# Loads issued ahead of use, dt tables made later, and fewer history columns in a state-space layer

**Trace summary.** The page is one execution under the profiler, slowest core; times in us unless marked ns, Lnnn a source line. Parts: engine busy times, 40 slices in busy tenths (PEclk is TensorE's granted clock), DMA queues, the critical chain, the costliest instruction groups (busy, mean ns, idle before and its releaser), DMA issues.

```text
span 4029.8 us, 56463 instructions; the slowest of 8 cores (3986.2 to 4029.8 us)
## 1 busy us (share of the span) xinstructions
PE 3712.6 (92%) x22330; PEld 1964.6 (49%) x22330; DVE 1750.3 (43%) x3581; ACT 1012.3 (25%) x1215; POOL 151.9 (4%) x228
## 2 busy tenths in 40 slices
PE   5577799999999999999999999999999999999999
PEld 4344445555555555555555555544444444444444
DVE  5334446667666666666666666640000010010011
ACT  4222233433333333333333333330000000000000
POOL 0000000000000000000000000000000000000000
PEclk9788899999999999999999999999999999999999
DMA  8544445655555555555555555567644765555552
GB/s 236 123 111 110 118 114 138 138 144 144 143 144 144 143 144 144 143 144 137 139 137 143 145 139 143 141 132 171 138 94 86 191 145 115 127 130 115 129 126 67
DMA packets 154354, 545.50 MB, mean 135 GB/s; under 512 B 16946, under 2 KB 49730, under 8 KB 116706
## 3 DMA queue, kind: packets, MB, share of 16 engines
q0 software_dynamic: 30832, 255.43, 34.4%
q1 hardware_dynamic: 114034, 277.96, 20.6%
q10 hardware_dynamic: 9216, 8.39, 0.7%
HBM read 726.79 MB, written 69.73 MB: 198 GB/s over the span
## 4 chain that ended last, share of the span: by engine, by line
PE 60%; DVE 18%; DMA 8%; issue 7%; ACT 5%; SPq 1%; DVEq 0%; ACTq 0%
PE bank L319 35%; PE bank L1131 22%; DVE cacc L501 6%; DMA nb<-scr_y 5%; DVE dd L871 4%; DMA xt<-x_oth 2%; ACT L505 2%; DVE cacc L498 1%; DVE bst L358 1%; DVE y L975 1%; DVE yg L980 1%; DVE xdec L889 1%; DMA xt<-x_win 1%; ACT hbc L431 1%; ACT sq L990 1%
## 5 line engine op out<-in xcount | busy, mean ns | idle before, releaser
L319 PE MATMUL bank<-xn,wr 128*128 128x512 bf16 (+2 forms) x13984 | 2664.5, 349 | 104.6 <-ACT hbc L431 95.0
L319 PEld LDWEIGHTS bank<-xn,wr 128*128 128x128 bf16 x13984 | 1366.4, 99 | 1253.7 <-issue 138.2
L1131 PE MATMUL bank<-nr,wo 128*128 128x512 bf16 x4096 | 886.0, 380 | 8.1 <-issue 8.1
L1131 PEld LDWEIGHTS bank<-nr,wo 128*128 128x128 bf16 x4096 | 401.1, 98 | 492.9 <-issue 11.2
L1144 DVE TENSOR_TENSOR tmpo<-bank,gl 128x512 f32<-128x512 f32 x64 | 44.3, 692 | 1156.1 <-PE bank L1131 1156.0
L501 DVE SCALAR_TENSOR_TENSOR cacc<-hbc,convw_sb,cacc 128x1056 f32<-128x1056 f32 (+2 forms) x240 | 320.4, 1335 | 25.4 <-DVE cacc L501 0.5
L924 DVE SCALAR_TENSOR_TENSOR stt<-stt,eal,bank 128x64 f32<-128x64 f32 x896 | 211.7, 277 | 48.5 <-DVE stt L924 1.8
L871 DVE TENSOR_SCALAR dd<-lbc,nacs 128x128 f32<-128x128 f32 x1024 | 206.4, 281 | 0.0
L73 POOL DMA_DIRECT2D wr<-w_in_s x145 | 109.0, 753 | 2452.9 <-PE bank L319 2431.0
L505 ACT ACT_TABLE_LOAD x72 | 92.4, 1283 | 378.3 <-DVE cacc L501 356.8
L1010 DVE SCALAR_TENSOR_TENSOR nb<-nb,nw_sb,rstd 128x1024 bf16<-128x1024 bf16 x64 | 82.2, 1285 | 233.6 <-DMA nb<-scr_y 217.0
(11 more groups left out here) (117 smaller groups left out, 1558.0 us busy)
## 6 DMA issues: line engine op xcount, KB each, us to landing
wr<-w_in_s POOLq DMA_DIRECT2D x145, 1024.0 KB, 9.4
lbc<-scr_acs SPq DMA_DIRECT2D x64, 1024.0 KB, 5.0
wo<-w_out_s POOLq DMA_DIRECT2D x32, 2048.0 KB, 15.8
wr<-w_ffn_s POOLq DMA_DIRECT2D x32, 1024.0 KB, 8.5
xt<-x_win SPq DMA_DIRECT2D x9, 2048.0 KB, 18.2
xt<-x_oth SPq DMA_DIRECT2D x8, 2048.0 KB, 10.1
gcb<-scr_G SPq DMA_DIRECT2D x64, 256.0 KB, 7.7
gcb<-scr_C SPq DMA_DIRECT2D x64, 256.0 KB, 7.8
```

The lines of the kernel that those rows point to most:

```text
L319: f = lambda e, k=k, last=last: e.matmul(pb[:, 0:n], wsb[:, k * 128:(k + 1) * 128], xn[:, k * W + c0:k * W + c0 + n], start=(k == 0), stop ...
L1131: f = lambda e, k=k: e.matmul(pb[:, :], wo[o % 3][:, k * 128:(k + 1) * 128], nrm(k, hf * 512, 512), start=(k == 0), stop=(k == 63), skip_g ...
```

**Old kernel.**

- times of three runs: 4299.4, 4192.8, 4032.6 us
- profiled execution, its time and the span of its slowest core: 4031.3 us, 4029.8 us
- TensorE busy: 3712.6 us (92%)
- VectorE busy: 1750.3 us (43%)
- ScalarE busy: 1012.3 us (25%)
- chain that ended last: PE 60%, DVE 18%, DMA 8%, issue 7%, ACT 5%

**Computes.**

```python
xn = _layernorm(x)                                  # x: 4 x 2048 x 4096
proj = xn @ in_proj_w.T                             # gate 8192 | hs 8192, B 1024, C 1024 | dt 128
hBC = silu(causal_conv4(hBC) + conv_b)              # depthwise, 4 taps
dt = softplus(dt + dt_bias); A_cs = cumsum(A * dt)  # in chunks of 128 tokens
Y_diag = ((C B^T) * exp(segsum(A_dt))) @ (hs * dt)
states = carried over the chunks, decayed by exp(A_cs)
y = Y_diag + C @ prev_states * exp(A_cs) + D * hs
xg = y * silu(gate)
xr = xg * rsqrt(mean(xg^2 over each of 8 groups of 1024) + EPS)
s = (xr * norm_weight) @ out_proj_w.T
q = mean of xn over tokens 611..2046; routing = softmax(q @ router_W.T + router_b)
g = silu(xn @ W.T + b + 2 * routed LoRA(xn))
out = x + s * g
```

**Modification.** The columns of history in front of the own 1024 tokens depend on the block: block 0 keeps all 128, block 1 has 80, block 2 has 64, blocks 3 to 7 have 48, and all later ones 24 (they had 32; blocks 0 to 7 had 128). B slabs 1 to 7 use the same counts. In the B and C stretch a tile of the other half is loaded 13 steps before its statistics instead of right before them, the first one ahead of the stretch; the convolutions of B0 and C0 come before the dt arithmetic, and the tables made from dt come at steps 9 to 17 instead of 1 to 6. `btst` and `gstg` get space of their own, G goes out in halves, and the order of the last first pieces is 1, 2, 0, with slab loads behind them. In the block loop `norm_load` is issued 12 steps before `side_norm` (6 in the last group).

```diff
+def look_back(b):
+    return (0, 48, 64, 80, 80, 80, 80, 80)[b] if b < 8 else 104
...
-        NEAR = [(96, 352), (448, 352), (800, 352)]
+        def ranges(c0):
+            n = [(W - c0 + 2 - j) // 3 for j in range(3)]
+            return [(c0, n[0]), (c0 + n[0], n[1]), (c0 + n[0] + n[1], n[2])]
...
-        for si in range(3):
+        for si in (1, 2, 0):
             first_piece(si, 2)
             first_take()
+        for _ in range(3):
+            load_slab()
...
+        b_tok = [conv(64, W, bf[:, :], hb_ev["B0"], ())]
+        c_tok = [conv(72, T, cf_[:, 0:T], hb_ev["C0"], (), 1, 3)]
         s = V.op(lambda e: e.scalar_tensor_tensor(dtmp[:, :], dtr[:, :], -1.0, dtr[:, :], ALU.mult, ALU.min),
                  dt_ev[-1], *own_ln)
...
-        put(1, tables, dtr, 128, dtT, False, dt_tok)
-        put(3, tables, acs, 128, nacs, True, acs_tok)
-        put(5, tables, dec, 0, decT, False, dec_tok)
-        put(6, window_flag)
-        put(7, b_tokens, 0)
-        put(9, g_products, 0)
+        put(2, b_tokens, 0)
+        put(5, g_products, 0)
+        put(9, tables, dtr, 128, dtT, False, dt_tok)
+        put(13, tables, acs, 128, nacs, True, acs_tok)
+        put(15, tables, dec, 0, decT, False, dec_tok)
+        put(17, window_flag)
...
-        for j in range(8):
-            put(10 + 18 * j, other_tile)
-            put(13 + 18 * j, other_norm)
-            put(20 + 18 * j, other_sum)
+        other_load()
+        put(6, other_stats)
+        put(9, other_norm)
+        put(14, other_sum)
+        for j in range(7):
+            put(22 + 20 * j, other_load)
+            put(35 + 20 * j, other_stats)
+            put(38 + 20 * j, other_norm)
+            put(43 + 20 * j, other_sum)
...
-            run(slab(THIRDS, take_hbc(THIRDS, "B%d" % g, 0)))
-            b_tok[0] = conv(64 + g, W, bf[:, :], hb_ev["B%d" % g], (bc["b_pe"],))
+            c0 = look_back(g)
+            run(slab(ranges(c0), take_hbc(ranges(c0), "B%d" % g, 0, 0)))
+            b_tok[0] = conv(64 + g, W - c0, bf[:, c0:W], hb_ev["B%d" % g], (bc["b_pe"],), 0, c0)
...
+        def norm_load(b):
+            i = b % 2
+            tk["nl%d" % i] = pnl[i].go(SY, nb[i][:, :], scr_y[b], tk["yg_st"][(b, 0)], tk["yg_st"][(b, 1)],
+                                       pns[i].now())
+
         def side_norm(b):
             i = b % 2
-            ld = pnl[i].go(SY, nb[i][:, :], scr_y[b], tk["yg_st"][(b, 0)], tk["yg_st"][(b, 1)], pns[i].now())
+            ld = tk["nl%d" % i]
...
+                put(s0 + gap * c + (4 if r < 7 else 10), norm_load, 8 * r + c)
                 put(s0 + gap * c + 16, side_norm, 8 * r + c)
```

More of the change, by code:

```diff
@@ L225, in build_nc @@
         xh = [at("xh0", HID, BF16, Z + 91680), at("xh1", HID, BF16, Z + 16384)]
-        dtr = at("dtr", W, F32, Z + 50720)
+        dtr = at("dtr", W, F32, Z + 54304)
         acs = at("acs", W, F32, Z + 79904)
@@ L234, in build_nc @@
         NR1 = 27
-        zer = at("zer", 512, F32, Z + 55328)
+        zer = at("zer", 128, F32, Z + 30208)
+        btst = at("btst", T, BF16, Z + 50720)
+        gstg = [at("gstg0", 512, BF16, Z + 52768), at("gstg1", 512, BF16, Z + 35360)]
         FZ = Z + 16384
@@ L295, in build_nc @@
         w_ld = []
-        w_free = []
+        w_free = {}
         group_free = [None, None]
@@ L303, in load_slab @@
                 return
-            w_ld.append(pw[i % 4].go(GP, wr[i % 4][:, :], slabs[i], w_free[i - 4] if i >= 4 else None))
+            w_ld.append(pw[i % 4].go(GP, wr[i % 4][:, :], slabs[i], w_free.get(i - 4)))
         for _ in range(3):
@@ L339, in slab @@
                 if ci == len(cols) - 1:
-                    w_free.append(tok)
+                    w_free[i] = tok
                     load_slab()
@@ L449, in first_piece @@
             if ci == 2:
-                w_free.append(tok)
-                load_slab()
+                w_free[si] = tok
             later.append((p, take, ci, pb, tok))
@@ L511, in build_nc @@
         bf, cf_ = hsT
-        btst, gstg = gsil
         own_ln = (xt_free[0], xt_free[1], xt_free[2])
-        s = A.op(lambda e: e.activation(acol_sb[:, :], alog_sb[:, :], AF.Exp), c_ld)
-        acol_tok = V.op(lambda e: e.tensor_scalar(acol_sb[:, :], acol_sb[:, :], -1.0, None, ALU.mult), s)
+        b_tok = [conv(64, W, bf[:, :], hb_ev["B0"], ())]
+        c_tok = [conv(72, T, cf_[:, 0:T], hb_ev["C0"], (), 1, 3)]
         s = V.op(lambda e: e.scalar_tensor_tensor(dtmp[:, :], dtr[:, :], -1.0, dtr[:, :], ALU.mult, ALU.min),
                  dt_ev[-1], *own_ln)
+        acol_tok = A.op(lambda e: e.activation(acol_sb[:, :], alog_sb[:, :], AF.Exp), c_ld)
         s = A.op(lambda e: e.activation(dtmp[:, :], dtmp[:, :], AF.Exp), s)
         dl = A.op(lambda e: e.activation(dtmp[:, :], dtmp[:, :], AF.Ln, bias=bone[:, 0:1]), s)
-        b_tok = [conv(64, W, bf[:, :], hb_ev["B0"], ())]
+        acol_tok = V.op(lambda e: e.tensor_scalar(acol_sb[:, :], acol_sb[:, :], -1.0, None, ALU.mult), acol_tok)
         s = V.op(lambda e: e.scalar_tensor_tensor(dtr[:, :], dtr[:, :], 0.0, dtmp[:, :], ALU.max, ALU.add), dl)
@@ L528, in build_nc @@
                 ALU.mult, ALU.add), s)
-        c_tok = [conv(72, T, cf_[:, 0:T], hb_ev["C0"], (), 1, 3)]
         pacs, pel, pz = port("acs"), port("el"), port("zero")
@@ L542, in build_nc @@
                         .broadcast_to((128, 1024)), el_st, *own_ln)
-        z_st = pz.go(SY, scr_n0.rearrange("n (j c) -> n j c", j=16),
-                     zer[:, :].rearrange("n (o c) -> n o c", o=1).broadcast_to((128, 16, 512)), c_v)
+        z_st = pz.go(SY, scr_n0.rearrange("n (j c) -> n j c", j=64),
+                     zer[:, :].rearrange("n (o c) -> n o c", o=1).broadcast_to((128, 64, 128)), c_v)
         tb_free = [None, None]
@@ L573, in window_flag @@
             fl["pe"] = tok
-        pBt, pGt, pCt = port("Bt"), port("Gt"), port("Ct")
-        bc = {"b": None, "g": None, "c": None, "bt": tr_free[0], "b_pe": None, "bt_pe": None}
+        pBt, pGt, pCt = port("Bt"), [port("Gt0"), port("Gt1")], port("Ct")
+        bc = {"b": None, "g0": None, "g1": None, "c": None, "bt": tr_free[0], "b_pe": None, "bt_pe": None}
         bc["c"] = pCt.go(SY, scr_C[0], cf_[:, 0:T], c_tok[0])
@@ L580, in build_nc, with other_load @@
         oth = list(range(8))
-        pending = []
-        def other_tile():
+        pending, loaded = [], []
+        def other_load():
             ti = oth.pop(0)
-            n = 10 + ti
             xb = ti % 2
@@ L588, in other_tile, with other_stats @@
                             *((fl["dt_pe"], fl["pe"], acs_st, eh_tok, el_tok) if xb == 1 else ()))
-            s = stats(n, xb, ld)
-            pending.append((n, xb, ld, s))
+            loaded.append((10 + ti, xb, ld))
+        def other_stats():
+            n, xb, ld = loaded.pop(0)
+            pending.append((n, xb, ld, stats(n, xb, ld)))
         def other_norm():
@@ L607, in b_tokens @@
                 tok = PE.op(f) if j == 7 else PE.mute(f)
-            bc["bt"] = V.op(lambda e: e.tensor_copy(btst[:, :], pbf), tok, bc["b"], fl["dt_pe"])
+            bc["bt"] = V.op(lambda e: e.tensor_copy(btst[:, :], pbf), tok, bc["b"])
             bc["b"] = pBt.go(SY, scr_B[g], btst[:, :], bc["bt"])
@@ L622, in g_products @@
                 g_free[hf] = V.op(lambda e, hf=hf, p=p: e.tensor_tensor(
-                    gstg[:, hf * 512:(hf + 1) * 512].rearrange("s (c l) -> s c l", c=4),
+                    gstg[hf][:, :].rearrange("s (c l) -> s c l", c=4),
                     bank[p][:, :].rearrange("s (c l) -> s c l", c=4),
                     cmask_sb[:, :].rearrange("s (o l) -> s o l", o=1).broadcast_to((128, 4, 128)),
-                    ALU.mult), tok, bc["g"], fl["dt_pe"])
+                    ALU.mult), tok, bc["g%d" % hf])
+                bc["g%d" % hf] = pGt[hf].go(SY, scr_G[g][:, hf * 512:(hf + 1) * 512], gstg[hf][:, :], g_free[hf])
             bc["b_pe"] = tok
-            bc["g"] = pGt.go(SY, scr_G[g], gstg[:, :], g_free[0], g_free[1])
         side = {}
@@ L652, in build_nc @@
                 put(s0 + 32, g_products, g)
-        for j in range(8):
-            put(10 + 18 * j, other_tile)
-            put(13 + 18 * j, other_norm)
-            put(20 + 18 * j, other_sum)
+        other_load()
[7 more added lines that the diff above has]
+            put(43 + 20 * j, other_sum)
         for g in range(1, 8):
-            u = g % 2
-            run(slab(THIRDS, take_hbc(THIRDS, "B%d" % g, 0)))
-            b_tok[0] = conv(64 + g, W, bf[:, :], hb_ev["B%d" % g], (bc["b_pe"],))
+            c0 = look_back(g)
+            run(slab(ranges(c0), take_hbc(ranges(c0), "B%d" % g, 0, 0)))
+            b_tok[0] = conv(64 + g, W - c0, bf[:, c0:W], hb_ev["B%d" % g], (bc["b_pe"],), 0, c0)
             run(slab(CTHIRDS, take_hbc(CTHIRDS, "C%d" % g, 1)))
@@ L664, in build_nc @@
         g_products(7)
-        bc_all = [bc["b"], bc["g"], bc["c"]]
+        bc_all = [bc["b"], bc["g0"], bc["g1"], bc["c"]]
         for left in sorted(side):
```

(13 more changed lines are left out.)

**Effect.** The kernel now needs 5.5% less time.

The changed kernel is faster: against the kernel before its time is 0.9445, with a 95% interval of 0.9321 to 0.9569. The profiled execution takes 3800.3 us (span 3798.7 us on the slowest core), beside 4031.3 us before. The median of its four runs, 4049.7 us, says little: in some executions of either kernel one die ran at a clock near 0.85, and those are left out of the ratio.

A forecast was written before the change was run, and what follows sets the result against it. The prediction took TensorE to be held in the block loop by VectorE's wait for the normalization's load. It summed 4031 - 160 (later blocks) - 7 (first eight blocks) - 100 (first stretch) = 3764 us, predicting 3765, range 3680 to 3900.

The forecast's parts named there:

- second term: First stretch, ahead of the blocks: tiles loaded 13 steps ahead, better clock and later dt save 100 us, other waits included.
- The step from VectorE's wait to TensorE's pace: Block loop: VectorE's 3.1 us load wait a block delays xdt, costing TensorE 2.1 us; loading 12 steps earlier nearly removes both.
- The loop term: Block loop: 31 us a block instead of 33.9, saving 160 us over 56 blocks, plus 7 us in the first eight.
- The step that fell short: First stretch: tiles loaded 13 steps ahead take away most of VectorE's 78.8 us wait and the 95.0 us eviction waits.
- The way to slower that the prediction feared: First stretch: statistics ahead of convolutions hold evictions 95 us more; with VectorE's saving lost, about 4125 us; slower had chance 0.01.
- Making the tables from dt later: First stretch: dt coming later removes some 20 us of waits more, within the 100 us.
- The loop term for them: Block loop, at 0.46 ns a column in 32 matmuls: eight columns fewer give 6 us, the first eight blocks 7 us.

**Why the prediction was right, and where its second term was too large.**

The prediction gave 3765 us, with a range of 3680 to 3900, and a clear gain; the profiled execution took 3800.3 us, 231 us less than the 4031.3 us of the kernel before. That the sum came within 35 us is in part luck, as errors cancel: what stands ahead of the 64 blocks (the first stretch) gave 41 us less than was forecast, the loop of the blocks 11 us more, and what follows, for which no change was forecast, took 6 us longer.

**The main cause is the normalization's load, issued 12 steps of 8 matmuls ahead of its use on VectorE.** With that alone added to the kernel before, the time fell from 4030.4 to 3864.5 us, 72% of the whole gain, and with only that taken out of the changed kernel, it rose from 3800.3 to 3974.0 us; as means of the cores the loop fell by 161 us and rose by 142. Before, VectorE met the load's wait, 3.1 us a block, in the middle of its in-order work; the scaled inputs xdt and xdec, which stand behind it, came out late, and TensorE stood still for them, 2.1 us a block. With the load alone moved, TensorE's idle time in the loop fell from 123.7 to 3.5 us for the same instructions.

**The step from VectorE's wait to TensorE's pace was right, and the earlier blocks had shown it.** The prediction compared the first blocks, in which nothing is normalized yet and TensorE never waits (31.4 us a block), with the later ones (33.9 us), and took 31 us for the later ones after the change, because VectorE might stop the gain with its other waits. It did not: by the weight-load records a block takes 30.5 us between 1500 and 2000 us, and VectorE's wait for the squares stayed at 141 us. The loop term was put at 167 us with the columns and measured 178 on the slowest core, 169 as the mean of the cores.

**Part of the loop's gain is the clock.** With the load alone moved, TensorE's busy time in the loop fell by 48.6 us at an unchanged number of instructions, as the mean granted clock went from 0.98 to 1.00, its upper level. The idle gaps of some 2 us in every block had cost time beyond their own length: behind about half of them the next sixteen products took 3.9 to 4.2 us instead of 2.55, at a granted clock of 0.64 in one such stretch. The Trainium skill, in "TensorE: Matmul & The Clock Gate", section "What's actually happening", says that the throttled level is the default and that activity releases it; the two loops agree, 0.98 with the gaps and 1.00 without them.

**The term that was mis-sized is the first stretch: 100 us were predicted, 59 measured on the slowest core (55 as the mean of the eight).** The step that fell short was that loading the tiles of the sequence's other half ahead of use takes most of VectorE's wait for them away. That is so for seven tiles of eight. The load of the first was put ahead of the work of the B and C slabs in the program, but stands in SyncE's queue behind the stores of the decays, of the zeros and of the first C slab, and is issued at 175.2 us, for 169.4 us in the kernel before; VectorE waits 34.7 us for it and TensorE 36.4 us. With this one load moved ahead of those stores, and nothing else changed, block 0 begins at 417.5 us (mean of the cores) instead of 452.3, and the kernel takes 3762.5 us. The first stretch would then have given 90 us of the predicted 100. The way to slower that the prediction feared, statistics that hold ScalarE's evictions for 95 us more, did not come: TensorE's waits for evictions fell from 95.0 to 48.2 us. With all tiles loaded at their use again the first stretch gained nothing (515.5 us for 507.1 before).

**The zero store's finer pieces are a cost that the prediction had not seen.** The tile of zeros, from which the initial states are stored, was cut to a quarter, so the store went out in 8192 pieces of 512 bytes for 2048 of 2 KB, and the next issue on that queue took 21.7 us for 6.3. With the store moved late into the stretch block 0 began 20 us earlier (432.6 us as the mean). That run takes the whole store away from there; the share of the finer pieces is an estimate from the issue times, about 16 us, and no run kept the old pieces. The store acts through the same wait as the load's place: with the load ahead of it, the issue behind the store still took 22.2 us, and no large wait hung on it.

**Making the tables from dt later was put at 20 us of waits, and this is not shown.** TensorE's waits at the table transposes fell from 19.1 us to 3.0, but a wait of 9.7 us for an eviction came up beside them, behind the dt arithmetic on ScalarE; that leaves some 6 us. No run moved the tables alone, nor the remaining parts of the change (G in halves, separate space for `btst` and `gstg`, the order of the first pieces).

**The columns did little, as forecast.** With the old counts put back the kernel took 3811.7 us, 11 us more. The loop term for them was 13 us and measured 9, because a column was put at 0.46 ns of a matmul and came to 0.29.

**What to carry to other kernels.**

When an engine with slack sits between a load and the busiest engine, look for the waits of that engine that stand in front of work the busiest engine needs next: a load at its use cost VectorE 3 us a block here, and TensorE 3 us a block with the clock. Compare a stretch with the suspected work to one of the same loop without it, as the first eight blocks allowed; that gave the loop's gain to within 7%. A load that is early in the program is early only if its queue lets it through, so read the queue's own timeline for what stands in front.

**What the runs showed of the hardware.**

- A store in more pieces held up its queue for longer. With 2048 pieces of 2 KB the issue behind the zero store took 5.6 to 6.9 us on the eight cores, with 8192 pieces of 512 bytes and the same 4 MB 21.4 to 23.5 us; the store itself landed after 19.4 and 26.9 us on the slowest core. So the queue behind it was held for about 16 us more, while the data took 7.5 us more. The two kernels differ in other things too, and no run changed the pieces alone; moved to 387.9 us, the store of 8192 pieces held the issues behind it again, for 12.1 us.
- The same matmuls took 2.4% less busy time (1978.7 for 2027.3 us) when gaps of 2 us in each block of 34 us were closed. Behind five of ten such gaps, of 2.2 to 2.9 us, sixteen products took 3.85 to 4.23 us; behind the other five, of 1.0 to 3.0 us, they ran at the usual pace, 2.55 us for sixteen.
- Loads that are not waited for evened out the cores: the loop's times spread over 39 us with the load at its use in the kernel before (2119.2 to 2158.4 us), and over 1 us after.
